# Expert weights and a layer's C spread over the partitions by DMA instead of by matmul, in a two-layer Mamba and MoE kernel on eight cores

## The chip, the cores and the metric

The kernel runs on the 8 cores of one Trainium2 chip. Each core computes 128 of the 1024 output tokens (batch element b = core // 2, half = core % 2); there is no traffic between cores. The metric is the time of one execution in microseconds (us), that of the slowest core. Engines: TensorE (PE), VectorE (DVE), ScalarE (ACT), GpSimd (POOL) and SyncE (SP), which issues nearly all DMAs.

## What is computed

Two layers. Each has a gated selective scan over the context, and a mixture of experts on the running x. Cut to what matters:

```python
def ssm(ctx, z, ...):                        # per batch element, L = 256 steps, DI = 256 channels, 16 states
    u = silu(causal_conv4(in_proj_w @ ctx) + conv_b)
    dt_lo, B, C = split(x_proj_w @ u)        # 8, 16, 16 rows
    delta = softplus(dt_proj_w @ dt_lo + dt_proj_b)
    state[t] = state[t-1] * exp(delta[t] * A) + delta[t] * u[t] * B[t]
    y[t] = sum_n(state[t] * C[t]) + D * u[t]
    return y * silu(z)

x = x + tanh(g_xattn[i]) * ssm(ctx, layernorm(x))
xn = layernorm(x)
w = top2_weights(router(xn))                 # layer 0: 14 experts of 176 units and a shared one of 352; layer 1: 16 of 128 and 256
x = x + tanh(g_ffn[i]) * (sum_e w[e] * down_e(silu(gate_e(xn)) * up_e(xn)) + shared(xn))
```

All experts are computed for all tokens; the weight of an expert that is not chosen is zero.

## The kernel before, in words

**States.** The 16 states of a layer's scan are taken in 8 units of two; units 0 to 7 are layer 0 (whole sequence), 8 to 15 layer 1 (both halves of the channels apart, only the core's own 128 tokens read). For a unit TensorE spreads two rows of B over all partitions (`brep`, a matmul of a selector with `bstack`), VectorE multiplies with delta*u (`bmul`) and scans (`scan`, `half_scan`), ScalarE makes the decays. C is spread by TensorE (`crep`), copied by ScalarE to `c_now` (`ccopy`), and GpSimd multiplies (`cmul`). In layer 0 TensorE sums the units in PSUM (`sum`); in layer 1 GpSimd adds them into `acc`.

**First FFN (layer 0).** 11 pieces of 256 hidden units, each for two token tiles or two halves of the units: 22 steps k. In step k TensorE computes gate and up (`gate_up`), ScalarE the tanh, VectorE silu and `hidden`; then the hidden units, which lie on partitions, must be multiplied with the weight of their expert for each token (`weigh`): GpSimd does it for steps 2 to 18, VectorE for 19 to 21. The down product (`down`) follows three steps later. For `weigh` the router's weights are turned (`cw_turn`) and split into three bf16 parts, which VectorE, ScalarE and GpSimd make in turn; then, for every step, TensorE spreads them with a 0/1 matrix `expert` (`cw_rep`), and ScalarE copies them to `cw_now` (`cw_copy`). The units 8 to 15 of layer 1's scan run in the steps 3 to 19 of this FFN.

**Second FFN (layer 1).** 9 pieces, for the core's own 128 tokens. Each weight is split into a high and a low part: ScalarE copies the high part (`hi`), GpSimd subtracts (`lo`). Pieces 0 to 5 are split in the steps 3, 6, 9, 12, 15 and 18 of the first FFN, piece 6 at its end, 7 and 8 in the second FFN. The high part takes the place of the first FFN's raw piece, so it waits for that piece's last use.

**Order.** `order()` writes one list of steps by hand; each engine runs through it and takes its own. Every engine works in program order, and waits on semaphores. SyncE's DMAs are one queue in program order: small inputs, six raw pieces of layer 0, 11 down pieces, `expert`, six raw pieces of layer 1 (L670 to L676), then it waits until the early tiles are free (L678 to L682) and loads five raw pieces of layer 0 and three of layer 1 in their place; then nine down pieces of layer 1, each after a down product.

## Time and profile before

| | |
|---|---|
| median of 3 runs | 154.06 us (153.5 to 154.12) |
| the profiled execution | 153.74 us |
| its span, slowest core (4) | 151.8 us; other cores 150.9 to 151.7 |
| PE busy | 134.3 us (89% of the span) |
| DVE busy | 123.2 us (81%) |
| ACT busy | 88.5 us (58%) |
| POOL busy | 93.7 us (62%) |
| DMA | 18.23 MB |

The span runs from the first to the last instruction of the core; 1.94 us of the execution lie outside of it. The page's second part cuts the span into 40 slices of 3.8 us:

```profile
PEclk9996555599999999999999999999999999999999
DMA  5789999999500009998201102202202000000001
```

A digit is tenths: of full speed for the clock that TensorE was granted, of busy time for the DMA engines. The DMA engines work up to 41 us and again from 57 to 72 us. Stages: projections and convolution up to 18 us; first scans (units 0 to 7) up to 47; gate, norm and router up to 62; first FFN with the scans of layer 1 up to 119; gate and norm of layer 1 up to 127; second FFN up to 149.

### The profile page before, as it was taken

The numbers are of one execution on the slowest core, as the hardware profiler recorded it, in microseconds if no ns is written. First come the engines' busy times: TensorE is split into PE (matmuls) and PEld (weight loads), VectorE is DVE, ScalarE is ACT, GpSimd is POOL, SyncE is SP. The second block draws the span as 40 slices with busy tenths as digits, with TensorE's granted clock in tenths as the row PEclk, the third lists the DMA queues.
The fourth block names the chain that finished last, engine by engine and source line by source line (L and its number), as shares of the span: only waits on it lengthen the run. The fifth ranks groups of instructions, "written<-read, shape, count | busy, mean of one in ns | idle before, by whom it ended". The sixth has DMA issues, their size and how long they took to land.

```text
span 151.6 us, 2391 instructions; the slowest of 8 cores (150.9 to 151.8 us)
## 1 busy us (share of the span) xinstructions
PE 134.3 (89%) x663; PEld 96.3 (64%) x663; DVE 123.2 (81%) x278; ACT 88.5 (58%) x202; POOL 93.7 (62%) x87
## 2 busy tenths in 40 slices
PE   6986575998797599989999999999999988999992
PEld 1452332453243398758887888888999535888892
DVE  0598999999998799998989889889845882868652
ACT  3269999969690122665947666684743322694540
POOL 4003357767682730285799998899899801099950
PEclk9996555599999999999999999999999999999999
DMA  5789999999500009998201102202202000000001
GB/s 140 146 267 349 315 244 319 318 318 385 211 8 0 0 13 275 268 305 321 70 18 54 69 6 69 69 0 69 69 4 69 0 0 2 4 0 0 2 0 35
DMA packets 7500, 18.23 MB, mean 120 GB/s; under 512 B 1088, under 2 KB 1856, under 8 KB 7488
## 3 DMA queue, kind: packets, MB, share of 16 engines
q1 hardware_dynamic: 7344, 17.96, 38.4%
q10 hardware_dynamic: 144, 0.13, 0.3%
q8 instruction: 5, 0.08, 0.2%
q14 instruction: 7, 0.06, 0.1%
HBM read 17.96 MB, written 0.13 MB: 119 GB/s over the span
## 4 chain that ended last, share of the span: by engine, by line
PE 60%; DVE 14%; ACT 10%; issue 7%; DMA 4%; POOL 3%; SPq 1%; DVEq 0%; ACTq 0%; POOLq 0%
PE ps_gu L1172 20%; PE ps_out L1213 9%; PE ps_gu L1187 7%; PE ps_out L1229 4%; PE ps_out L1087 4%; DMA ctx_t<-ctx_in 4%; ACT ps_decay L917 2%; PE ps_b L1043 2%; PE ps_b L1187 2%; PE ps_t L1247 2%; POOL wide_hl L715 2%; DVE state L1628 1%; DVE state L1641 1%; PE ps_b L1059 1%; PE ps_out L1070 1%
## 5 line engine op out<-in xcount | busy, mean ns | idle before, releaser
L1172 PE MATMUL ps_gu<-xn_next,wide_raw 128*128 128x256 f32 (+1 forms) x224 | 42.6, 338 | 0.5 <-ACT xn_next L816 0.5
L1172 PEld LDWEIGHTS ps_gu<-xn_next,wide_raw 128*128 128x128 f32 x224 | 35.0, 191 | 3.7 <-ACT xn_next L816 0.7
L995 ACT ACTIVATE th<-ps_gu 128x256 f32<-128x256 f32 x29 | 11.1, 384 | 26.9 <-PE ps_gu L1172 22.2
L715 POOL TENSOR_TENSOR wide_hl<-wide_raw,wide_hl 128x1024 fp32r<-128x1024 f32 x9 | 21.3, 2371 | 3.8 <-ACT wide_hl L816 3.0
L645 POOL TENSOR_TENSOR state<-state,c_now 128x1024 f32<-128x1024 f32 (+1 forms) x9 | 17.9, 1994 | 7.7 <-DVE state L1641 7.7
L1213 PE MATMUL ps_out<-down_w,hid 128*128 128x256 f32 x88 | 22.5, 384 | 0.0
L1653 DVE TENSOR_TENSOR_SCAN state<-ps_x,state 128x512 f32<-128x512 f32 x16 | 19.6, 1223 | 0.5
L1694 DVE SCALAR_TENSOR_TENSOR th<-th,ps_gu 128x256 f32<-128x256 f32 x29 | 12.1, 417 | 7.1 <-ACT th L995 6.9
L1213 PEld LDWEIGHTS ps_out<-down_w,hid 128*128 128x128 f32 x88 | 15.2, 190 | 2.1 <-issue 0.2
L1641 DVE TENSOR_TENSOR_SCAN state<-ps_decay,state 128x1024 f32<-128x1024 f32 x7 | 15.9, 2278 | 0.0
L733 POOL TENSOR_TENSOR down_lo<-down_w,down_hi 128x512 fp32r<-128x512 f32 x9 | 11.4, 1295 | 7.0 <-DVE cw L1588 7.0
L902 ACT ACTIVATE ps_x<-delta,a_neg 128x255 f32<-128x255 f32 x32 | 14.0, 474 | 0.9 <-DVE state L1653 0.8
L723 POOL TENSOR_TENSOR hid<-hid,z_normed 128x256 f32<-128x256 f32 x17 | 12.2, 729 | 2.8 <-ACT z_normed L816 2.0
L917 ACT ACTIVATE ps_decay<-delta,a_neg 128x255 f32<-128x255 f32 x32 | 13.3, 469 | 0.5 <-DVE state L1641 0.5
L1087 PE MATMUL ps_out<-state,const 128*128 128x512 f32 x24 | 12.1, 628 | 0.5 <-POOL state L645 0.5
L1648 DVE TENSOR_TENSOR state<-du,ps_b 128x512 f32<-128x512 f32 x16 | 10.8, 676 | 0.0
L816 ACT ACTIVATE wide_hl<-wide_raw 128x1024 fp32r<-128x1024 f32 x9 | 9.5, 1052 | 0.0
L776 POOL TENSOR_TENSOR acc<-acc,state 128x512 f32<-128x512 f32 x7 | 8.9, 1271 | 0.5
L1603 DVE TENSOR_TENSOR hid<-ps_gu,th 128x256 f32<-128x256 f32 x20 | 8.5, 424 | 0.7
L768 POOL TENSOR_TENSOR state<-state,c_now 128x512 f32<-128x512 f32 x7 | 8.9, 1272 | 0.0
L1187 PE MATMUL ps_gu<-wide_hl,xn_hi 128*128 128x512 f32 x28 | 7.9, 404 | 0.5 <-issue 0.5
L1087 PEld LDWEIGHTS ps_out<-state,const 128*128 128x128 f32 x24 | 4.6, 209 | 5.7 <-issue 4.3
(208 smaller groups left out, 247.1 us busy)
## 6 DMA issues: line engine op xcount, KB each, us to landing
wide_raw<-wide_in SPq DMA_DIRECT2D x20, 512.0 KB, 11.4
down_w<-down_in SPq DMA_DIRECT2D x20, 256.0 KB, 13.1
expert<-expert_in SPq DMA_DIRECT2D x1, 704.0 KB, 14.0
pack<-pack_in SPq DMA_DIRECT2D x2, 273.0 KB, 7.1
conv_w<-conv_in SPq DMA_DIRECT2D x2, 133.0 KB, 3.9
x<-x_in SPq DMA_DIRECT2D x1, 256.0 KB, 3.7
ctx_t<-ctx_in ACTq DMA_DIRECT2D x1, 129.5 KB, 3.3
ctx_t<-ctx_in SPq DMA_DIRECT2D x1, 129.5 KB, 5.5
```

What stands on the lines that cost most here:

```text
L645: return ops.tensor_tensor(states, states, c.broadcast_to([P, halves.stop - halves.start, 2, L]), ALU.mult)
L715: nc.gpsimd.tensor_tensor(wide_hl[:, j, 0], wide_raw[:, j, 0], wide_hl[:, j, 1].bitcast(F32), ALU.subtract).then_inc(wide_lo_done, 1)
L723: nc.gpsimd.tensor_tensor(hid[:, i % HID_PLACES], hid[:, i % HID_PLACES], cw_now[:, n % 2], ALU.mult).then_inc(hid_by_pool, 1)
L902: ins = nc.scalar.activation(ps_x[:, i * L + 1:(i + 1) * L], delta[:, 1, h, 1:L], ACT.Exp, scale=a_neg[:, 1, n:n + 1])
L917: ins = nc.scalar.activation(ps_decay[g % 2][:, o + 1:o + L], delta[:, 0, h, 1:L], ACT.Exp, scale=a_neg[:, 0, n:n + 1])
L1087: mm = pe.matmul(ps_out[0][:], ident, unit(g)[:, :, i], start=False, stop=False)
L1172: mm = pe.matmul(gu_bank(arg)[:, out_cols], wide_raw[:, j, 1, first:first + P], xn_next[:, d, tokens], start=(d == 0), stop=(d == NH - 1))
L1187: mm = pe.matmul(gu_bank(arg)[:], xn, w, start=(i == 0), stop=(i == len(prods) - 1))
L1213: mm = pe.matmul(ps_out[tile][:, 0:D], hid[:, arg % HID_PLACES, at:at + P], down_w[:, j, blk * D:(blk + 1) * D], start=(j == blk == 0), st ...
L1641: nc.vector.tensor_tensor_scan(s, a[:], s, 0.0, ALU.mult, ALU.add).then_inc(scan_done, 1)
L1653: nc.vector.tensor_tensor_scan(s, ps_x[:], s, 0.0, ALU.mult, ALU.add).then_inc(scan_done, 1)
L1694: nc.vector.scalar_tensor_tensor(out=th[:, arg % HIDS], in0=th[:, arg % HIDS], scalar=1.0, in1=gu_bank(arg)[:, 0:PIECE], op0=ALU.add, op1= ...
```

## The change

- The expert weights go another way. The turned weights (16 x 256, float32) are copied once to SBUF (`cw_t`), stored by SyncE to a DRAM tensor `cw_far`, and for each of the steps 2 to 21 SyncE issues one to four DMAs that read one row of it for many partitions, into one of four places of `cw_now`. `cw_rep`, `cw_copy`, `cw_rest`, the three bf16 parts, the matrix `expert` and its load are gone. For steps 19 to 21, ScalarE copies a place into PSUM for VectorE (`cw_place`).
- C of layer 1 (16 x 128) is stored to `c_far` and spread by two DMAs, of eight rows each, to `c_more` and `c_now`; the latter waits until unit 7 is weighted. `crep` and `ccopy` of units 8 to 15 are gone. `rest` gets a place of its own, so the late loads no longer wait for B's split.
- Two raw pieces of layer 1 are loaded ahead of the down pieces and split in the first scans, behind `cmul` of units 1 and 3; their high parts lie in the free places 9 and 10. Pieces 2 to 5 are split in the steps 6, 9, 12, 15.
- D*u of layer 1 (`weigh_u(1)`) is computed by GpSimd ahead of its list, and `factors` runs behind scan 1 instead of 2.

Cut to its core:

```diff
-GATE_UNIT = 2
+GATE_UNIT = 1
...
-SPLIT_AT = (3, 6, 9, 12, 15, 18)
+SPLIT_AT = {2: 6, 3: 9, 4: 12, 5: 15}
+
+EARLY_SPLIT_AT = {1: 0, 3: 1}
+HIGH_PLACES = {0: 9, 1: 10}
...
-CW_FIRST = {7: 5, 19: 18}
-CW_AT = {4: 2, 5: 3, 6: 4, 19: 19, 20: 20, 21: 21}
-CW_AT.update({k: k - 1 for k in range(7, 19)})
-
-SCAN_STEP, CREP_STEP = 3, 5
+WEIGH_FIRST = {7: 5, 19: 18}
+WEIGH_AT = {4: 2, 5: 3, 6: 4, 19: 19, 20: 20, 21: 21}
+WEIGH_AT.update({k: k - 1 for k in range(7, 19)})
+
+CW_PLACES = 4
+
+SCAN_STEP = 3
...
         o.append(("cmul", g))
+        if g in EARLY_SPLIT_AT:
+            o.extend([("hi", (1, EARLY_SPLIT_AT[g])), ("lo", (1, EARLY_SPLIT_AT[g]))])
...
+        cw_now, cw3 = (z_normed[:, 0], z_normed[:, 1], z_silu[:, 0], z_silu[:, 1]), z_pick
+
+        def cw_parts(i):
+
+            j, out = FFN[i][1], []
+            for blk, tokens, cols in parts_of(i):
+                for f0, f1, e in segments(0, j):
+                    f0, f1 = max(f0, blk * P) - blk * P, min(f1, (blk + 1) * P) - blk * P
+                    if f0 < f1:
+                        out.append((slice(f0, f1), cols, e, tokens))
+            return out
+
+        def cw_place(i):
+            return (i - UNWEIGHED[-1] - 1) % CW_PLACES
+
+        def cw_spread(i):
+
+            return 16 * sum(len(cw_parts(m)) for m in range(UNWEIGHED[-1] + 1, i + 1) if cw_place(m) == cw_place(i))
...
             for j in range(EARLY_PLACES):
                 raw(0, j)
+            for j in HIGH_PLACES:
+                raw(1, j)
             for j in range(NP[0]):
                 down(0, j)
-            load(expert[:], expert_in, expert_s)
             for j in range(EARLY_PLACES):
-                raw(1, j)
+                if j not in HIGH_PLACES:
+                    raw(1, j)
+
+
+            sp.wait_ge(proj_copied, 2)
+            sp.dma_start(c_far, rest[2 * GRP + NS:3 * GRP, 1, OWN:L]).then_inc(c_stored, 16)
+            sp.wait_ge(c_stored, 16)
+            for n, place in enumerate((c_more, c_now)):
+                if n:
+                    wait_weighted(sp, LAST_UNIT)
+                half = c_far[n * NQ:(n + 1) * NQ].rearrange("n l -> (n l)").unsqueeze(0).broadcast_to([P, NQ * OWN])
+                sp.dma_start(place[:].rearrange("p a b -> p (a b)"), half).then_inc(c_s[n], 16)
...
-            sp.wait_ge(b_split, 2)
...
+            def down_next(j):
 
                 sp.wait_ge(down_done, NH * (j + 1))
                 down(1, j)
+
+            sp.wait_ge(cw_turned, 1)
+            sp.dma_start(cw_far, cw_t[:]).then_inc(cw_stored, 16)
+            sp.wait_ge(cw_stored, 16)
+            for i in range(UNWEIGHED[-1] + 1, FIRST[1]):
+                if i % 2 and i >= 7:
+                    down_next((i - 7) // 2)
+                before = i - CW_PLACES
+                if before in BY_POOL:
+                    sp.wait_ge(hid_by_pool, BY_POOL.index(before) + 1)
+                for rows, cols, e, tokens in cw_parts(i):
+                    weights = cw_far[e:e + 1, tokens].broadcast_to([rows.stop - rows.start, tokens.stop - tokens.start])
+                    sp.dma_start(cw_now[cw_place(i)][rows, cols], weights).then_inc(cw_s[cw_place(i)], 16)
+            down_next(NP[1] - 1)
...
+            weigh_u(1)
...
-                act.wait_ge(gu_psum, NH * (j + 1))
-                copy(wide_hl[:, j, 1], wide_raw[:, j, 0]).then_inc(wide_hi_done, 1)
+                if j not in HIGH_PLACES:
+
+                    act.wait_ge(gu_psum, NH * (j + 1))
+                copy(high(j), wide_raw[:, j, 0]).then_inc(wide_hi_done, 1)
...
-                    copy(cw_t[:], cw_bank).then_inc(cw_high, 1)
-                    act.wait_ge(cw_rest_done, 1)
-                    copy(cw_t[2 * GRP:], cw_rest[2 * GRP:, 0]).then_inc(cw_mid, 1)
-                elif what == "cw_copy":
-                    n = BY_POOL.index(arg)
-                    act.wait_ge(cw_rep_psum, arg - 1)
-                    wait(act, hid_by_pool, n - 1)
-                    copy(cw_now[:, n % 2], cw_bank).then_inc(cw_copied, 1)
+                    copy(cw_t[:], cw_bank[0:GRP // 2]).then_inc(cw_turned, 1)
+                elif what == "cw_place":
+
+                    n = BY_VECTOR.index(arg)
+                    act.wait_ge(cw_s[cw_place(arg)], cw_spread(arg))
+                    wait(act, hid_by_vector, n)
+                    copy(cw_bank, cw_now[cw_place(arg)]).then_inc(cw_placed, 1)
...
-                elif what == "cw_rep":
-                    pe.wait_ge(cw_split, 1)
-                    pe.wait_ge(expert_s, 16)
-                    pe.wait_ge(c_copied, copies[0])
-                    cw_taken()
-                    j = FFN[arg][1]
-                    for blk, tokens, cols in parts_of(arg):
-                        first = (j * CHUNKS + blk) * P
-                        mm = pe.matmul(cw_bank[:, cols], expert[:, first:first + P], cw_t[:, tokens], start=True, stop=True)
-                    mm.then_inc(cw_rep_psum, 1)
-                    reps[0] = arg
...
-                    for t in range(NH):
-                        three = [P, 3, ne]
-                        ins = nc.vector.scalar_tensor_tensor(out=cw_group(t, 0, ne), in0=e[:, t].unsqueeze(1).broadcast_to(three),
-                                                             scalar=0.5, in1=mk[:, t].unsqueeze(1).broadcast_to(three),
-                                                             op0=ALU.add, op1=ALU.mult)
-                    ins.then_inc(cw_ready, 1)
+                    nc.vector.scalar_tensor_tensor(out=cw3[:, :, 0:ne], in0=e, scalar=0.5, in1=mk, op0=ALU.add,
+                                                   op1=ALU.mult).then_inc(cw_ready, 1)
```

`wait_weighted(sp, LAST_UNIT)` waits for the last product of GpSimd and VectorE with C in layer 0.

## Rows read from the trace of the kernel before

**Rows 1.** The page, part 4: the chain that ended last, by engine.
```profile
PE 60%; DVE 14%; ACT 10%; issue 7%; DMA 4%; POOL 3%; SPq 1%; DVEq 0%; ACTq 0%; POOLq 0%
```

**Rows 2.** Timeline of VectorE, first scans: start, duration, instruction, tiles.
```profile
32.53 1.19 DVE L1628 TENSOR_TENSOR state<-du,ps_x 128x1024 f32<-128x1024 f32 x1
```

**Rows 3.** Windows view: length, busy us of PE, PEld, DVE, ACT, POOL; clock, DMA.
```profile
66.11:119.33 53.22, 53.09 (x301) 44.91 (x301) 45.53 (x77) 32.72 (x81) 47.37 (x41) 1.00 0.24 77
```

**Rows 4.** Waits of VectorE from 66 to 111 us: total us, times, longest.
```profile
DVE th L1694 <- ACT th L995: 3.2, 10, 0.4
```

**Rows 5.** The page, part 5: the high and the low part of a piece; busy, mean ns.
```profile
L715 POOL TENSOR_TENSOR wide_hl<-wide_raw,wide_hl 128x1024 fp32r<-128x1024 f32 x9 | 21.3, 2371 | 3.8 <-ACT wide_hl L816 3.0
...
L816 ACT ACTIVATE wide_hl<-wide_raw 128x1024 fp32r<-128x1024 f32 x9 | 9.5, 1052 | 0.0
```

**Rows 6.** Timeline of GpSimd, units 6 and 7 (the first starts 3.31 us behind unit 5's).
```profile
42.69 3.72 POOL L645 TENSOR_TENSOR state<-state,c_now 128x512 f32<-128x512 f32 x3 [0.96 <-DVE state L1641]
```

**Rows 7.** Timeline of TensorE, first scans; in brackets idle time before, and its releaser.
```profile
26.73 0.61 PE L1059 MATMUL ps_out<-bstack,sel 128*128 128x256 bf16 x2 [1.03 <-ACT c_now L816]
...
28.84 3.16 PE L1087 MATMUL ps_out<-state,const 128*128 128x512 f32 x4
31.84 0.38 PE L1059 MATMUL ps_x<-bstack,sel 128*128 128x256 bf16 x2
```

**Rows 8.** Timeline of TensorE in core 1: the same first sum.
```profile
27.93 2.15 PE L1087 MATMUL ps_out<-state,const 128*128 128x512 f32 x4
```

**Rows 9.** Timeline of VectorE in core 0: the product of unit 5.
```profile
31.72 1.22 DVE L1628 TENSOR_TENSOR state<-du,ps_x 128x1024 f32<-128x1024 f32 x1 [0.23 <-PE ps_x L1059]
```

**Rows 10.** Timelines of ScalarE, TensorE, GpSimd, TensorE: the first spread expert weights.
```profile
62.03 0.38 ACT L816 ACTIVATE cw_t<-ps_t 128x256 bf16<-128x256 f32 x1 [0.51 <-PE ps_t L1237]
...
65.98 0.27 PE L1059 MATMUL ps_t<-bstack,sel 128*128 128x128 bf16 x2 [0.43 <-ACT z_normed L816]
...
67.76 0.73 POOL L723 TENSOR_TENSOR hid<-hid,z_normed 128x256 f32<-128x256 f32 x1
...
68.63 1.10 PE L1213 MATMUL ps_out<-down_w,hid 128*128 128x256 f32 x4
```

**Rows 11.** Issue to landing: by tile (down_w, x_own), and DMA view (sel; KB, us).
```profile
DMA to landing us min/median/max: 2.4/13.0/14.9
...
DMA to landing us min/median/max: 1.7/1.7/1.7
...
sel<-sel_in SPq DMA_DIRECT2D x1, 8.0 KB, 6.3
```

**Rows 12.** SyncE's late issues; windows of 2 us (last two: DMA share, GB/s).
```profile
54.88 4.82 SPq L653 DMA_DIRECT2D wide_raw<-wide_in  x8
...
70.00:72.00 2.00, 2.00 (x11) 1.69 (x10) 1.70 (x2) 0.73 (x4) 1.03 (x1) 1.00 0.83 328
72.00:74.00 2.00, 2.00 (x11) 1.57 (x10) 1.85 (x4) 2.00 (x6) 0.73 (x1) 1.00 0.21 35
```

**Rows 13.** Timeline of TensorE: step 6, step 15 whole, starts of 16 and 21.
```profile
69.68 1.95 PE L1172 MATMUL ps_gu<-xn_next,wide_raw 128*128 128x256 f32 x8
...
96.04 1.89 PE L1172 MATMUL ps_gu<-xn_next,wide_raw 128*128 128x256 f32 x8
97.77 0.38 PE L1059 MATMUL ps_b<-bstack,sel 128*128 128x256 bf16 x2
97.98 0.27 PE L1247 MATMUL ps_t<-cw_t,expert 128*128 128x256 bf16 x1
98.09 1.03 PE L1213 MATMUL ps_out<-down_w,hid 128*128 128x256 f32 x4
98.96 0.28 PE L1059 MATMUL ps_t<-bstack,sel 128*128 128x128 bf16 x2
99.07 1.95 PE L1172 MATMUL ps_gu<-xn_next,wide_raw 128*128 128x256 f32 x8
...
113.76 1.95 PE L1172 MATMUL ps_gu<-xn_next,wide_raw 128*128 128x128 f32 x16
```

More of the change, by code:

```diff
@@ L185, in order @@
         slots.setdefault(k + 2, []).append(("cmul", NQ + p))
-    for j, k in enumerate(SPLIT_AT):
+    for j, k in SPLIT_AT.items():
         slots.setdefault(k, []).extend([("hi", (1, j)), ("lo", (1, j))])
@@ L281, in wait, with build @@
         eng.wait_ge(sem, value)
[L284 removed]
+def build(nc, x_in, ctx_in, conv_in, pack_in, wide_in, down_in, row_in, const_in, sel_in, cw_far, c_far, out):
     with ExitStack() as stack:
@@ L347, in build @@
         cw = sb("cw", [P, 1, EXPERTS[1] + 1])
-        cw_t = sb("cw_t", [P, L], BF16)
-        expert = sb("expert", [P, NP[0] * CHUNKS * P], BF16)
+        cw_t = sb("cw_t", [GRP // 2, L])
         lg = sb("lg", [P, NH, 32])
@@ L397, in build @@
         sel_s = sem("sel_loaded")
-        expert_s = sem("expert_loaded")
+        c_stored = sem("c_stored")
+        c_s = [sem(f"c_spread{n}") for n in range(2)]
+        cw_stored = sem("cw_stored")
+        cw_s = [sem(f"cw_spread{n}") for n in range(CW_PLACES)]
         x_s = sem("x_loaded")
@@ L507, in build, with high @@
         down_done = sem("down_done")
+        def high(j):
+            return wide_hl[:, HIGH_PLACES[j], 0] if j in HIGH_PLACES else wide_hl[:, j, 1]
         def pk(y, name):
@@ L556, in c_bank @@
         def c_bank(g):
-            return ps_out[1][:, 0:2 * L] if g < NQ else ps_t[:, 2 * OWN:4 * OWN]
+            return ps_out[1][:, 0:2 * L]
         def halves_done(g, h):
@@ L686, in _ @@
                 raw(1, j)
-            for j in range(NP[1]):
+            def down_next(j):
                 sp.wait_ge(down_done, NH * (j + 1))
                 down(1, j)
+            sp.wait_ge(cw_turned, 1)
[11 more added lines that the diff above has]
+            down_next(NP[1] - 1)
             sp.wait_ge(x_added, NH + 1)
@@ L790, in _ @@
                     softplus_rest(pool, nc.gpsimd, arg)
-                elif what == "skip":
-                    weigh_u(arg)
                 elif what == "lo":
@@ L927, in _ @@
                         wait_weighted(act, arg - 2)
-                    copy(c_now[:, arg % 2, 0:cols], c_bank(arg)).then_inc(c_copied, 1)
+                    copy(c_now[:, arg % 2], c_bank(arg)).then_inc(c_copied, 1)
                 elif what == "decay":
@@ L1181, in _ @@
                         pe.wait_ge(wide_lo_done, j + 1)
-                        prods = [(xn[:, d], wide_hl[:, j, w, d * 2 * PIECE:(d + 1) * 2 * PIECE])
-                                 for xn, w in ((xn_hi, 1), (xn_hi, 0), (xn_lo, 1)) for d in range(NH)]
+                        prods = [(xn[:, d], w[:, d * 2 * PIECE:(d + 1) * 2 * PIECE])
+                                 for xn, w in ((xn_hi, high(j)), (xn_hi, wide_hl[:, j, 0]), (xn_lo, high(j))) for d in range(NH)]
                     for i, (xn, w) in enumerate(prods):
@@ L1757 @@
     row = np.arange(P) % GRP
-    owner = np.concatenate([np.full(f1 - f0, e) for j in range(NP[0]) for f0, f1, e in segments(0, j)])
     shared = {
@@ L1764 @@
                                  halves(f1("router_w").T).reshape(P, -1)], 1),
-        "expert": ((np.arange(P)[:, None] >= GRP) & (row[:, None] == owner[None, :])).astype(ml_dtypes.bfloat16),
         "sel": ((np.arange(P)[:, None] >= GRP) & (row[:, None] == np.arange(2 * NS)[None, :])).astype(ml_dtypes.bfloat16),
```

76 lines of the change are left out of this document (23 added, 53 removed).

## The prediction

> **What bounds the kernel now.** I read the page's part 4 first: the chain of work that ended last is 60% TensorE, 14% VectorE and 10% ScalarE [rows 1], so each stage has its own limit and has to be read alone. Three stages matter here. In the first scans (about 18 to 47 us) VectorE runs products and scans without a gap: the product of unit 5 starts at 32.53 [rows 2], directly behind the scan before it. From 48 to 62 us a serial chain of short VectorE instructions (norm, router) leads to the transposed expert weights at 62.4. In the first FFN (62 to 119 us) TensorE is busy for 53.09 of 53.22 us, VectorE for 45.53 and GpSimd for 47.37 [rows 3]: TensorE sets the pace, the two others follow closely. VectorE's own idle time between 66 and 111 us, all of it before a silu, is only 3.2 us [rows 4]. The second FFN is TensorE alone, and the change leaves its instructions as they are.
>
> The profiled execution took 153.74 us, with a span of 151.8 on its slowest core; 1.94 us lie around the span. The median of the three runs is 154.06, so 0.3 us are added at the end.
>
> **Part 1, first scans: two splits are added.** Behind the product with C of units 1 and 3, ScalarE now makes a high part (1.052 us each) and GpSimd a low part (2.371 us each) [rows 5]. GpSimd has room: it waits 0.96 us in each unit of 3.31 [rows 6], so each low part makes it 1.4 us late and it has caught up two units later; the second lag is gone by unit 6. The D products of layer 1 (two scalings, some 2 us) now run on GpSimd before unit 0, where it idles; they cost 0.1 us at most. Moving three tiny VectorE instructions by one unit costs nothing, as they still run once.
>
> ScalarE has no such room early. Its first high part stands between the decays of unit 2 and the copy of C for unit 2. TensorE is waiting for that copy (1.03 us idle before 26.73), then does the first sum (3.16 us from 28.84) and the broadcast of B for unit 5, which ends at 32.22 [rows 7]. VectorE needs it at 32.53: the slack is 0.3 us. Back to back a high part takes about 0.95, so without more the product of unit 5 moves by 0.65. What makes it uncertain is TensorE's clock. By the page's line of the granted clock it is at its lower level (0.5, 1.2 GHz) up to 30 us and at 2.4 GHz from there, so it rose inside that sum; in core 1 the rise came earlier and the same sum took 2.15 us [rows 8]; in core 0 VectorE already waits 0.23 us for this broadcast [rows 9]. If the rise stays where it was, half of the shifted work runs at twice the speed and core 4 loses about 0.15; if it moves by as much as the copy, the loss is 0.65; in a core that loses its early rise it is 1 us. Bounds: 0.1 and 1.2; I take **+0.5**. The second high part falls into an idle stretch of ScalarE (it waits 1.6 us before the next copy) and costs nothing; if that cover were gone it would be 1 us.
>
> **Part 2, router.** The combine weights are written once, not in three groups per token tile: one instruction less on the chain, **-0.1**. The chain then loses the split of the transposed weights into three bf16 parts: a VectorE subtraction, a second ScalarE copy and a GpSimd subtraction.
>
> **Part 3, expert weights through DRAM.** Before, the copy of the turned weights starts at 62.03, the spread weights of step 2 are multiplied on GpSimd at 67.76, and the down product of step 2 follows at 68.63 [rows 10]. Now: the copy ends at 62.4 + 0.4 = 62.8. SyncE stores 16 KB to DRAM, waits, then issues two broadcasts for step 2 (its hidden units belong to two owners). No row shows a store in the middle of the kernel; the nearest are the final store (128 KB, 1.7 us to landing) and the quickest load of down weights (256 KB, 2.4 us) [rows 11]. On an empty queue: 62.8 + 0.1 + 1.7 + 0.1 + 0.4 (second issue) + 2.4 = 67.5.
>
> The queue isn't empty. The eight late loads of 512 KB are issued from 54.88, and with one load of 256 KB the transfers end at 72.2 (328 GB/s from 70 to 72, then 35) [rows 12]: 17.3 us. In the changed kernel SyncE no longer waits for B's split of layer 1 but for the last weighted unit, which GpSimd ends at 46.41 [rows 6]. So the same loads start at about 46.4 + 0.5 + 0.1 = 47.0. They are preceded by C's spread (0.52 MB, 1.6 us at 328 GB/s) and no longer followed by the 0.26 MB (0.8 us): they end at 47.0 + 17.3 + 1.6 - 0.8 = 65.1. A small transfer behind large ones waits for them: 8 KB of selectors took 6.3 us [rows 11]. The store thus lands at 65.3, the second broadcast at 65.3 + 0.1 + 0.4 + 2.4 = 68.2, and with 0.73 us for the product [rows 10] the down product of step 2 starts at **69.0**. TensorE itself would be ready sooner: before, it was free at 65.55 and waited 0.43 us for a copy [rows 10]. Without that wait and one spread matmul, gate and up of step 5 start at 65.8 and end, with B's broadcast, at 67.8. It now waits 1.2 us for the weights.
>
> The Trainium skill, DMA: Bandwidth & Descriptors, "Anatomy of one DMA", gives a fixed cost of about 2.0 us for each transfer, heaviest where the target is HBM. By that rule the round trip is an estimated 2.04 + 2.3 us, where the rows give 1.7 + 2.4; the down product would start 0.2 later.
>
> So gate and up of step 6 start at 69.0 + 0.87 = 69.9 against 69.68: **+0.2**, with parts 1 and 2 contained in it.
>
> **Part 4, the steady steps.** One step of TensorE is gate and up 1.73 (96.04 to 97.77), in every second step B's broadcast 0.21, the experts' spread 0.11, the down product 0.87, and in every second step C's spread 0.11 [rows 13]. The 0.11s go. From step 6 to step 21 TensorE took 113.76 - 69.68 = 44.08 us [rows 13]. The change leaves 15 steps of 1.75 + 0.87 (gate and up with their gap to the neighbours) and six broadcasts of 0.21 to 0.22: 39.3 + 1.3 = 40.6. That is -3.46: 17 spreads for experts and six for C (2.5 us), and some 0.9 us of small waits of these spreads for ScalarE's copies. The last spread before the tail gives another -0.11. Together **-3.57**.
>
> This saving is real only if the others keep up. VectorE needs 2.70 us a step in steps 3 to 18 (its spacing where it has no wait), TensorE then 2.73 on average: VectorE follows, with 0.03 to spare. ScalarE loses 17 copies of weights and 8 of C and is no limit. GpSimd: 47.37 busy [rows 3], less one low part (2.37) and the 1.7 us of another that lie in the stretch: 43.3 in 49.7 us. Per two steps in 6 to 17 it needs 5.6 us against 5.46, but begins without the low part of step 3; by hand its product of step 15 is then done 0.4 us before the down product wants it. So nothing is lost, narrowly. Each later broadcast is issued four steps (10.9 us) ahead of its product, behind a wait for GpSimd's product of step i-4 and one for a down product; the loads of down weights queued with them are late by a few us and are first needed at the end of this FFN.
>
> The early place of two raw pieces costs the down weights 3.4 us of queue; they are wanted from 61.8 on, and the page's second part has the queue empty from 42. Earlier late loads gain nothing, since no step waited for them.
>
> **Sum.** +0.2 - 3.57 = -3.4 on the span: 148.4, a profiled execution of 150.4, and a median of **150.7 us**. The tail (gate, norm, second FFN) shifts as a whole.
>
> **The rivals.**
> *A, free round trip.* The loads are out of the queue in time, or the store slips between them: weights in SBUF at 67.0 to 67.5, the down product at 68.2 at most, or TensorE's 67.8. For: the 4.7 MB at 328 GB/s [rows 12] take 14.4 us; with 2 us to the first byte they end at 63.4. Another -0.9: 149.8.
> *B, another engine is the bound in steps 6 to 18.* GpSimd at 5.6 instead of 5.46 for two steps, or VectorE held by small waits at 2.75 a step: 0.3 to 0.8 back, 151.3. Against: only 3.2 us of VectorE's time were idle [rows 4], but they suffice. For: the margins are 0.03 and 0.4 us.
> *C, the first scans lose more.* ScalarE's lateness meets the clock's rise in the slowest core: 1.0 to 1.5 instead of 0.5, 151.4 to 151.7. It counts in full, since loads and router both follow it.
> *D, slower: the experts' store stands behind the late loads for long.* All is serial: loads, store, broadcast, product, down product, gate and up. Each us by which the loads end after 65 is one us of the kernel. It decides against the change from 69.2 on (0.8 us over before needs 4.2 more). If C's path (store, wait, first spread, wait for the last unit) or slower transfers let them end at 73, as at 72.2 before plus 1.6 less 0.8, the down product starts at 76.9: +8.1 - 3.6 = +4.5, 158.6. Against: the wait at 46.4 is the only late one on SyncE.
> The Trainium skill, same page, "Queues, rings and completion order", has each DMA engine consume its descriptors in the order of the ring. By it A's "slips between" is excluded, and D has its mechanism; the trace agrees (6.3 us for 8 KB).
> *E, no effect.* The spread matmuls fill time that TensorE must wait anyway. Against: TensorE has no idle time there [rows 3, 13]. 154.1.
>
> **Numbers.** Forecast 0.46, A 0.17, B 0.10, C 0.10, D 0.11, E 0.06. The range reaches from A with a loss of 0.1 in the scans (149.5) to C with slower broadcasts (1 us): 152.7. About 0.5% (0.8 us) is what a measurement here can tell: faster by more 0.83, within it 0.06, slower 0.11.
>
> **What would show it.** Scans: VectorE's product of unit 5 waits for ps_x between 0.1 and 1 us. Part 3: TensorE waits before the down product of step 2, released by GpSimd, which waited for a DMA; the store lands just after the late loads end (about 65). Part 4: two steps take 5.46 us; no matmul onto ps_t until the second FFN but the transposes; VectorE's waits for tanh go down to almost none. Wrong would be: the loads ending after 68, gaps before down products in steps 10 to 18 released by GpSimd, or scans that end more than 1.2 us late.

## The result, and the profile after

The changed kernel takes 153.23 us in the median of 19 runs, the kernel before 154.17 in 19 runs beside it: ratio **0.9918, 95% interval 0.9895 to 0.994**. The forecast was 150.7 us, a ratio of 0.978. The change is faster, as forecast, but by little more than a third of what was forecast, and 153.23 lies above the range. Some executions of every kernel are longer because half of the chip runs at a lower granted clock; the ratios and their intervals leave them out, the medians quoted beside them do not (153.23 / 154.17 is 0.994). The profiled execution took 153.14 us with a span of 151.3 on its slowest core. The list of cores is the first view to read:

```profile
core 0: 150.1 us, clock 0.943
...
core 2: 147.3 us, clock 0.941
core 3: 150.6 us, clock 0.941
core 4: 148.0 us, clock 0.941
core 5: 150.3 us, clock 0.943
core 6: 151.3 us, clock 0.921
core 7: 147.6 us, clock 0.942
```

Before, all eight cores lay between 150.9 and 151.8. Now one core of each pair (0 of 0/1, 3 of 2/3, 5, 6) takes 150 to 151 and its mate 147 to 148. Other executions of the same kernel have the same picture with other cores: in one of 152.11 us the late ones are 0, 3, 4 and 7, in one of 151.92 us 1, 2, 5 and 6. Half of the cores did what was forecast (148.4) and better; the time is that of the other half.

The page of core 6, chain by engine (beside [rows 1]) and two rows of part 5, shows what is new: the spread weights are waited for, and the down products wait for GpSimd.

```profile
PE 60%; DVE 13%; ACT 12%; issue 6%; DMA 4%; POOL 3%; SPq 0%; DVEq 0%; POOLq 0%
...
L1237 PE MATMUL ps_out<-down_w,hid 128*128 128x256 f32 x88 | 22.7, 386 | 1.8 <-POOL hid L767 1.8
...
L767 POOL TENSOR_TENSOR hid<-hid,z_normed 128x256 f32<-128x256 f32 x9 | 6.5, 727 | 16.7 <-DMA z_normed<-cw_far 16.7
```

Where each core lost it can be read from the same milestones in the timelines of all cores; three cores beside the forecast's own numbers (starts in us):

| milestone | forecast | core 6 | core 3 | core 2 |
|---|---|---|---|---|
| VectorE's product of unit 5 | 33.0 | 33.39 | 32.27 | 32.20 |
| copy to cw_t | 62.4 | 62.81 | 61.66 | 61.61 |
| store landed (first broadcast issued) | 65.3 | 66.38 | 65.22 | 63.91 |
| down product of step 2 | 69.0 | 70.09 | 69.36 | 67.73 |
| gate and up of step 6 | 69.9 | 71.41 | 70.29 | 68.67 |
| gate and up of step 21 | 110.5 | 113.33 | 110.91 | 109.29 |
| second FFN | 124.1 | 126.96 | 126.20 | 122.92 |
| span | 148.4 | 151.3 | 150.6 | 147.3 |

(The forecast's 124.1 is 110.5 + the 13.75 of before - 0.11; from there to the end it is 24.3 to 24.5 us in both kernels.) Three losses stand out, and they strike different cores.

**The scans.** TensorE now waits 1.98 us for the copy of C against 1.03 [rows 7], the 0.95 of a high part, in core 6 as in core 2. The first sum behind it takes 3.62 in core 6, 2.65 in core 2, where the clock rose earlier. Timeline of TensorE, core 6, with the first sum of core 2 below it; then VectorE, core 6:

```profile
27.23 0.61 PE L1096 MATMUL ps_out<-bstack,sel 128*128 128x256 bf16 x2 [1.98 <-ACT c_now L853]
...
29.34 3.62 PE L1124 MATMUL ps_out<-state,const 128*128 128x512 f32 x4
32.75 0.55 PE L1096 MATMUL ps_x<-bstack,sel 128*128 128x256 bf16 x2
...
29.23 2.65 PE L1124 MATMUL ps_out<-state,const 128*128 128x512 f32 x4
...
33.39 1.22 DVE L1637 TENSOR_TENSOR state<-du,ps_x 128x1024 f32<-128x1024 f32 x1 [1.22 <-PE ps_x L1096]
```

VectorE waits 1.09 to 1.22 us for the broadcast of B in cores 1, 6 and 7, 0.39 to 0.69 in 0, 4 and 5, not at all in 2 and 3 (before: 0.23 in core 0 alone, [rows 9]). Core 6 would have begun the product at 32.17 without its wait, core 0 at 32.91: core 0 is late for another reason, since its scans began late (18.23, the others 17.0 to 17.7).

**The round trip.** Timelines of SyncE, GpSimd and TensorE in core 6. The store lands 3.2 us after its issue, the weights 2.8 us after theirs, and TensorE waits 1.77 us:

```profile
63.21 0.33 SPq L724 DMA_DIRECT2D cw_far<-cw_t  x1
66.38 1.26 SPq L734 DMA_DIRECT2D z_normed<-cw_far  x3
...
69.22 0.72 POOL L767 TENSOR_TENSOR hid<-hid,z_normed 128x256 f32<-128x256 f32 x1 [15.66 <-DMA z_normed<-cw_far]
...
67.94 0.38 PE L1096 MATMUL ps_b<-bstack,sel 128*128 128x256 bf16 x2
70.09 1.52 PE L1237 MATMUL ps_out<-down_w,hid 128*128 128x256 f32 x4 [1.77 <-POOL hid L767]
71.41 3.19 PE L1196 MATMUL ps_gu<-xn_next,wide_raw 128*128 128x256 f32 x8
74.44 1.03 PE L1237 MATMUL ps_out<-down_w,hid 128*128 128x256 f32 x4
```

The down product then takes 1.52 us instead of some 1.03, gate and up 3.19 instead of 1.89: the clock fell to its lower level behind that wait (windows of core 6: the last three numbers are the granted clock, 0.50 being 1.2 GHz, the DMA share and GB/s):

```profile
68.00:70.00 2.00, 0.32 (x2) 0.04 (x2) 1.97 (x4) 1.21 (x3) 0.72 (x1) 1.00 0.66 125
70.00:72.00 2.00, 1.91 (x6) 1.61 (x7) 1.64 (x2) 0.04 (x1) 1.01 (x2) 0.66 0.76 132
72.00:74.00 2.00, 2.00 (x7) 1.53 (x6) 0.00 (x0) 0.00 (x0) 1.41 (x2) 0.50 0.66 215
74.00:76.00 2.00, 2.00 (x11) 1.77 (x10) 0.91 (x3) 1.36 (x4) 0.25 (x1) 0.99 0.16 47
```

From step 6 to step 21 core 6 took 41.92 us, cores 0, 2, 3 and 5 took 40.6 each, the others 40.8 or 40.9 (before 44.1).

That the late loads end later in one core of a pair is seen in the GB/s of 58 to 68 us (quarters of a us), core 2 and then core 3. Core 2's late loads fade from 61.5 on and end at 63.5; core 3 goes on at up to 442 and ends near 64.8:

```profile
GB/s 377 377 361 360 295 279 262 246 279 393 393 360 410 279 213 229 197 180 115 135 41 4 0 0 0 0 0 49 90 139 107 172 115 98 90 74 57 217 213 127
...
GB/s 344 377 279 459 311 377 279 360 410 279 311 197 344 377 328 311 426 377 442 397 291 320 160 98 41 16 21 0 0 0 0 0 29 94 94 82 90 4 74 74
```

From its issue to that of the first broadcast, which waits for it, the store took 1.5 to 2.1 us in cores 1, 2, 4 and 7, 2.7 to 3.2 in 0, 3, 5 and 6. In core 5 the broadcast was slow too: 4.1 us from issue to GpSimd's product, 2.8 to 3.3 in the others.

**The tail.** In cores 0, 3 and 5 the stretch from step 21 to the second FFN takes 14.4 to 15.3 us instead of 13.6. Core 3, GpSimd, SyncE, ScalarE and TensorE: GpSimd's product of step 17 frees the place, the last broadcast is issued at 108.16 and is not there until 115.4; ScalarE's copy of it, VectorE's product and the last down product follow.

```profile
107.40 0.73 POOL L767 TENSOR_TENSOR hid<-hid,z_silu 128x256 f32<-128x256 f32 x1
...
108.16 1.24 SPq L734 DMA_DIRECT2D z_silu<-cw_far  x3
...
115.40 0.39 ACT L853 ACTIVATE ps_t<-z_silu 128x256 f32<-128x256 f32 x1 [2.12 <-DMA z_silu<-cw_far]
...
116.46 1.10 PE L1237 MATMUL ps_out<-down_w,hid 128*128 128x256 f32 x4 [1.01 <-DVE hid L1626]
```

### The profile page after: what moved, and what is told of

Read it like the earlier page. It is cut to its first block, busy times and chain, and to the rows that moved or that the text cites. A ratio compares the mean times of both kernels' runs of the same rounds, so it can differ in the third digit from the quotient of the medians.

```text
span 151.3 us, 2256 instructions; the slowest of 8 cores (147.3 to 151.3 us)
## 1 busy us (share of the span) xinstructions
PE 132.3 (87%) x623; PEld 95.7 (63%) x623; DVE 121.7 (80%) x276; ACT 82.6 (55%) x179; POOL 92.4 (61%) x86
## 4 chain that ended last, share of the span: by engine, by line
PE 60%; DVE 13%; ACT 12%; issue 6%; DMA 4%; POOL 3%; SPq 0%; DVEq 0%; POOLq 0%
PE ps_gu L1196 22%; PE ps_out L1237 10%; PE ps_gu L1211 7%; PE ps_out L1253 4%; ACT ps_decay L956 3%; PE ps_out L1124 2%; DMA cw_far<-cw_t 2%; PE ps_b L1211 2%; PE ps_b L1080 2%; PE ps_out L1080 2%; DVE state L1650 2%; POOL wide_hl L760 2%; DMA z_normed<-cw_far 2%; DVE state L1637 1%; PE ps_gu L1056 1%
## 5 line engine op out<-in xcount | busy, mean ns | idle before, releaser
L1196 PE MATMUL ps_gu<-xn_next,wide_raw 128*128 128x256 f32 (+1 forms) x224 | 43.3, 342 | 0.5 <-ACT xn_next L853 0.5
L1196 PEld LDWEIGHTS ps_gu<-xn_next,wide_raw 128*128 128x128 f32 x224 | 36.8, 195 | 4.7 <-ACT xn_next L853 0.7
L1237 PEld LDWEIGHTS ps_out<-down_w,hid 128*128 128x128 f32 x88 | 15.8, 191 | 4.1 <-issue 2.4
L767 POOL TENSOR_TENSOR hid<-hid,z_normed 128x256 f32<-128x256 f32 x9 | 6.5, 727 | 16.7 <-DMA z_normed<-cw_far 16.7
L941 ACT ACTIVATE ps_x<-delta,a_neg 128x255 f32<-128x255 f32 x32 | 13.9, 467 | 3.6 <-DVE state L1662 3.0
L1124 PE MATMUL ps_out<-state,const 128*128 128x512 f32 x24 | 13.1, 675 | 0.4 <-POOL state L664 0.4
L1657 DVE TENSOR_TENSOR state<-du,ps_b 128x512 f32<-128x512 f32 x16 | 10.8, 677 | 0.0
L1096 PE MATMUL ps_b<-bstack,sel 128*128 128x256 bf16 x24 | 5.3, 306 | 2.4 <-POOL bstack L644 1.4
```

The costliest lines, as they stand in the source:

```text
L941: ins = nc.scalar.activation(ps_x[:, i * L + 1:(i + 1) * L], delta[:, 1, h, 1:L], ACT.Exp, scale=a_neg[:, 1, n:n + 1])
L1124: mm = pe.matmul(ps_out[0][:], ident, unit(g)[:, :, i], start=False, stop=False)
L1196: mm = pe.matmul(gu_bank(arg)[:, out_cols], wide_raw[:, j, 1, first:first + P], xn_next[:, d, tokens], start=(d == 0), stop=(d == NH - 1))
L1237: mm = pe.matmul(ps_out[tile][:, 0:D], hid[:, arg % HID_PLACES, at:at + P], down_w[:, j, blk * D:(blk + 1) * D], start=(j == blk == 0), st ...
```

## The experiments

The kernel before takes somewhat different times on different chips (154.2 to 155.4), so each ratio is to the kernel before on the same chip. A "gap" is the time from the copy of the turned weights to GpSimd's product of step 2; a "tail" is the time from gate and up of step 21 to the second FFN.

**One cure at a time.** Three edits of the changed kernel, one for each loss.

*e1_late_raw:* layer 1's last three raw pieces leave the block of late loads.

```diff
+RAW_BEFORE = {8: 6, 10: 7, 12: 8}
...
-            for j in range(EARLY_PLACES, NP[1]):
-                raw(1, j)
...
+                if i in RAW_BEFORE:
+                    raw(1, RAW_BEFORE[i])
```

> The changed kernel with one thing moved: layer 1's raw pieces 6, 7 and 8 (1.5 MB of the 4.2 MB of late loads) are issued before the weights' broadcasts of steps 8, 10 and 12, no longer ahead of the store of the expert weights. Theory (the store stands behind the late loads, and in the slower core of each pair of cores the loads end late): the loads end 5 us earlier, the first product with weights on GpSimd starts at about 67 in all eight cores (now 66.9 in four and 68.5 to 69.2 in the other four), the slowest core's span falls from 151.3 to 149.0 to 149.8, ratio to the kernel before 0.978 to 0.983. Rival (the broadcasts themselves are slow in one core of each pair, whatever stands ahead of them): that product stays at 68.5 or later in four cores and the time stays at 0.990 to 0.994 of the kernel before.

Measured: 0.9864 (0.9811 to 0.9918). The gap is 4.7 to 5.8 us in all cores, where it had been 6.1 to 7.2 in four of them. The cure works, but the time stays above the 0.978 to 0.983 of the theory, since six cores wait 0.7 to 1.2 us in the scans and seven have a tail of 13.9 to 15.8.

*e2_places:* the weights of steps 18 to 21 get places of their own in c_more (free once the first four units of layer 1 have been weighted with it) and are issued earlier, ahead of the last down weights.

```diff
-            return (i - UNWEIGHED[-1] - 1) % CW_PLACES
+            return (i - UNWEIGHED[-1] - 1) % CW_PLACES if i < 18 else CW_PLACES + i - 18
...
-            for i in range(UNWEIGHED[-1] + 1, FIRST[1]):
+            for i in (*range(UNWEIGHED[-1] + 1, 16), 18, 16, 19, 17, 20, 21):
...
```

> The changed kernel with four more places for spread weights: those of steps 18 to 21 go to c_more, which is free after unit 11, and are issued some four steps earlier; the loads of layer 1's down pieces 5 to 8 follow them. Theory (the last broadcasts land too late in the slower cores, since each waits for GpSimd's product four steps earlier and then takes 5 to 6 us): from the start of gate and up of step 21 to the second FFN every core takes 13.6 us (now 13.6 in five cores, 14.4 to 15.3 in three); the slow cores gain 0.8 to 1.6, the slowest 0 to 1, ratio 0.985 to 0.991. Rival (GpSimd or ScalarE are late there of themselves): 14.4 and more stays in some cores, ratio 0.990 to 0.994.

Measured: 0.9867 (0.9816 to 0.9918), tail 13.61 to 13.64 in all eight cores. The lateness of the last broadcasts is thus the whole of the tail's loss: it goes where they are issued earlier.

*e3_hi_later:* ScalarE's first high part goes behind the copy of C for unit 2.

```diff
         o.append(("ccopy", g))
+        if g == 2:
+            o.append(("hi", (1, 0)))
...
```

> The changed kernel with ScalarE's first high part behind the copy of C of unit 2 instead of ahead of it; GpSimd's work is unmoved. Theory (that high part delays the copy, the first sum and B's broadcast of unit 5, on which VectorE waits): VectorE's wait ahead of the product of unit 5 goes from 0.3 to 1.3 us to at most 0.2, all cores gain 0.2 to 1.0, ratio 0.986 to 0.990. Rival (the scans are late for GpSimd's added low part): the wait stays and so does the time, 0.990 to 0.994.

Measured: 0.9925 (0.987 to 0.998). No core waits ahead of the product of unit 5 (31.7 to 32.4); TensorE's wait for the copy is back at 1.04 in core 0. So the wait went as the theory has it, the time as the rival has it: the tail was 14.4 to 16.5 us in six cores of this profile, among them three of the four cores whose mean clock was 0.94.

**All three, and all but one.**

e4_all has the three edits together; each of the next three kernels is e4_all with one of them left out: the moved late loads, the places, the later high part.

> The three edits of the runs before it together. Theory (three separate losses, the rest of the change does what was forecast): all cores end at 146.5 to 148, ratio 0.962 to 0.970. Rival (slow broadcasts in one core of a pair bind whatever is done about the queue and the places): slowest core above 149, ratio 0.975 or more.

Measured for e4_all: **0.9687 (0.9644 to 0.9731)**, median 150.31 us; again as g1_all 0.9687 (0.9595 to 0.978) and as g4_all 0.9699 (0.9635 to 0.9764). This beats both kernels: 3.1% under before, some 2.3% under the changed one (0.9687 / 0.9918). List of cores, then VectorE's first product of the scans in core 7:

```profile
core 0: 147.3 us, clock 0.942
core 1: 147.7 us, clock 0.942
...
core 6: 147.3 us, clock 0.930
core 7: 148.8 us, clock 0.954
...
19.39 1.22 DVE L1645 TENSOR_TENSOR state<-du,ps_b 128x1024 f32<-128x1024 f32 x1
```

The slowest core is now set by something that no cure touched. Core 7's scans begin at 19.39, those of the other seven at 16.92 to 17.52. In g1_all and g4_all one core again begins at 18.9 and 19.3 and is the slowest. Which core it is changes, and why it begins late is open; in the profile of the kernel before the starts are 16.80 to 17.93. In three other cores of e4_all the steps 6 to 21 take 41.2 to 41.4 us, with short waits for GpSimd.

> The kernel with the three edits (e4_all), without the one that moves three raw loads: all eight late loads stand ahead of the store again. Theory (the queue costs in the slower core of each pair): from the copy of the turned weights to the first product on GpSimd four cores take 6.1 us or more and four 4.7 to 5.3 (in e4_all 4.7 to 5.7), slowest core 1.0 to 1.6 us later than in e4_all, ratio 0.976 to 0.981. Rival (the queue is no cause, only the pair's broadcasts): ratio as e4_all, 0.969.

f1_no_late: 0.9866 (0.9766 to 0.9965), above what was expected. The gap is 6.5 to 6.9 again in cores 0, 2 and 3, and the clock fell in cores 2 and 3.

> e4_all without the four more places. Theory (the last broadcasts are late in the slower cores): from gate and up of step 21 to the second FFN 14.3 to 15.5 us in at least three cores against 13.6; ratio 0.976 to 0.982. Rival (with the queue clear these broadcasts are in time): 13.6 in all cores, 0.969.

f2_no_places: 0.9841 (0.9762 to 0.9919), also above, tail 14.0 to 17.1 in seven cores.

> e4_all with ScalarE's first high part again ahead of the copy of C of unit 2. Theory: VectorE waits 0.4 to 1.2 us ahead of the product of unit 5 in most cores, since the low clock of TensorE lasts longer than its late start; slowest core +1.0, ratio 0.974 to 0.977. Rival (the slot costs only what the clock's phase leaves, 0.3 on average): 0.970 to 0.972.

f3_no_hi: 0.973 (0.9662 to 0.9798), between its theory and its rival, with waits of 0.8 to 1.2 us for B's broadcast in four cores.

By the ratios against e4_all's 0.9687, leaving one cure out costs 1.8% for the late loads (2.8 us), 1.5% for the late last broadcasts (2.4) and 0.4% for the high part (0.7). They add up to 3.8%, but leaving out all three, the changed kernel itself, costs 0.9918 - 0.9687 = 2.3%: each strikes other cores, and the slowest core pays only for its own. That is why a single cure showed so little. The intervals of these ratios are 1 to 2% wide. Those of f1_no_late and f2_no_places lie clear of e4_all's (at most 0.9731), but their order is open; that of f3_no_hi takes in e4_all's, so the 0.4% is not shown by the time, only the waits are. The runs f1 to f4 were made on one chip, on which e4_all itself was not run and where the ratio rests on two executions of the kernel before.

**Does TensorE set the pace in the steady steps?** f4_dummy puts one idle matmul of 0.11 us, as long as a spread, ahead of the down products of steps 4 to 15 of e4_all.

```diff
+                    if 4 <= arg < 16:
+                        pe.matmul(ps_t[:, L:2 * L], idle[:, 0:P], idle[:, 0:L], start=True, stop=True)
```

> e4_all with a bf16 matmul of 256 columns, whose result nobody reads, ahead of each of 12 down products (steps 4 to 15), as the removed matmuls that spread the weights were. Theory (TensorE is the bound in these steps): 12 x 0.11 = 1.3 us from step 6 to step 21 in every core (40.6 to about 41.8 us), ratio 0.977 to 0.979. Rival (VectorE, at 2.70 a step, or GpSimd is now the bound and hides them): 0.4 us or less, 0.969 to 0.972.

Measured: 0.9769 (0.9675 to 0.9862). Step 6 to step 21 takes 41.7 in six cores against 40.6: 1.1 us for the twelve of them, which all lie in it and are 1.3 us long. Step by step, against core 2 of e4_all, eleven cost 0.11 each. The twelfth, ahead of the down product of step 5, costs nothing: in e4_all that step takes 2.86 us where its like take 2.59, so TensorE had a small gap there, and it takes 2.74 here. A matmul removed is thus worth its length in all steps but that one, as part 4 assumed. The time itself is too coarse to say so (the interval reaches e4_all's).

```profile
98.68 0.27 PE L1235 MATMUL ps_t<-idle 128*128 128x256 bf16 x1
98.79 1.03 PE L1247 MATMUL ps_out<-down_w,hid 128*128 128x256 f32 x4
```

**Ring or bandwidth?** f5_actq is f1_no_late with the store and the first broadcasts on ScalarE's own DMA queue.

```diff
-            sp.dma_start(cw_far, cw_t[:]).then_inc(cw_stored, 16)
...
+                    act.wait_ge(cw_turned, 1)
+                    act.dma_start(cw_far, cw_t[:]).then_inc(cw_stored, 16)
...
```

> As f1_no_late (the late loads all issued early, as in the changed kernel; the places and the high part's order as in e4_all), but the store of the experts' weights and the broadcasts of steps 2 and 3 are issued from ScalarE's own DMA queue, so they stand in no ring behind the late loads. Theory (order of the ring): from the copy of the turned weights to GpSimd's product of step 2 it takes at most 5.7 us in every core, as in e4_all (f1_no_late had 6.5 to 6.9 in three cores), and the ratio to the kernel before is 0.970 to 0.975. Rival (the late loads take the bandwidth of HBM or of the pair of cores, whatever the ring): one core of each pair still takes 6.5 or more, ratio 0.980 to 0.987.

Measured: 1.0002 (0.9955 to 1.0048). The gap is 5.5 to 8.8 us; five cores take over 6.5. The cleanest number is the store's own time from issue to the first broadcast's: 1.5 to 3.0 us on a queue that holds nothing else, 1.4 to 2.6 in f1_no_late on SyncE's, and 1.42 to 1.47 in every core of e4_all and g1_all, where the loads are out of the way. Core 5 of f5_actq, timeline of ScalarE, then windows (DMA share and GB/s last): the loads are done by about 64, the store a us later.

```profile
62.01 0.33 ACTq L1052 DMA_DIRECT2D cw_far<-cw_t  x1
...
65.03 1.31 ACTq L1058 DMA_DIRECT2D z_normed<-cw_far  x3
```

```profile
62.00:64.00 2.00, 2.00 (x12) 1.74 (x11) 1.94 (x5) 0.87 (x2) 0.00 (x0) 1.00 0.94 383
64.00:66.00 2.00, 2.00 (x11) 1.77 (x10) 1.22 (x1) 0.00 (x0) 0.00 (x0) 1.00 0.09 35
```

So a queue of its own does not get the store past the loads: its place in a ring is not what holds it up. That the busy DMA engines or the memory do is what is left, and which of them no run here separates. The Trainium skill, DMA: Bandwidth & Descriptors, "Issuing engines are not separate DMA queues", has DMAs started by different engines run on the same 16 DMA engines and interleave. The 1.5 to 3.0 us of the store on ScalarE's queue agree with that. The rest of f5_actq's loss is of its own making (SyncE issues the broadcasts of step 4 at the same moment as ScalarE those of step 2, and ScalarE's tanh stands behind three issues), so its total time does not judge the theory; with 1.0002 both the theory's range and the rival's (0.970 to 0.987 together) missed.

**No store at all?** f6_direct is e4_all with the broadcasts read from the SBUF tensor.

```diff
-            sp.dma_start(cw_far, cw_t[:]).then_inc(cw_stored, 16)
-            sp.wait_ge(cw_stored, 16)
...
-                    weights = cw_far[e:e + 1, tokens].broadcast_to([rows.stop - rows.start, tokens.stop - tokens.start])
+                    weights = cw_t[e:e + 1, tokens].unsqueeze(1).broadcast_to([1, rows.stop - rows.start, tokens.stop - tokens.start])
```

> As e4_all, but the broadcasts read the experts' weights from the SBUF tensor itself; the store to DRAM (1.6 to 1.9 us from issue to landing) and its wait are gone. Theory (the store is a third of the round trip and nothing takes its place): copy to GpSimd's product of step 2 takes 2.8 to 3.9 us, less than TensorE needs to be ready for the down product of step 2 (about 67.0 before the clock's effects), slowest core 0.8 to 1.0 us less than in e4_all, ratio 0.960 to 0.965. Rival (a broadcast that reads one partition of SBUF is slower than one from DRAM, some 3 us more for each): 5 us or more, ratio 0.970 or above, with the tail after step 21 longer than 13.65.

Measured: 1.2015 (1.1904 to 1.2126), 186.09 us. A broadcast out of one SBUF partition takes 7.5 us to landing in the median of core 4's 39 (16 to 128 KB each); from 61 to 75 us the core moves 28 GB/s while its DMA engines are 66% busy. DMA view of core 4 for that stretch (DMA share in tenths, then issues with KB and us to landing):

```profile
DMA  0000003897795958988576865486959868795987
GB/s 0 0 0 0 0 0 29 35 32 26 26 32 18 38 56 97 97 29 29 21 26 26 29 26 23 23 38 23 35 18 35 29 21 29 23 35 18 32 29 23
...
z_silu<-cw_t SPq DMA_DIRECT2D x2, 64.0 KB, 11.3
```

The Trainium skill, same page, "Specifications", gives SBUF's side as 16 ports of 32 B at 850 MHz, an estimated 27 GB/s for one of them. Each broadcast here reads a single partition, and the measured 28 is near that; that the port is the limit is argued, no run here shows it. What the run does show is that the detour through DRAM is not a cost to be saved but what makes the spread fast.

**What is the round trip worth now?** g2_no_trip is e4_all with the broadcasts of steps 2 and 3 read from an input and issued ahead of the store; it leaves out the true weights of these two steps.

```diff
+            for i in (2, 3):
+                for rows, cols, e, tokens in cw_parts(i):
+                    weights = down_in[0][0][e:e + 1, tokens].broadcast_to([rows.stop - rows.start, tokens.stop - tokens.start])
+                    sp.dma_start(cw_now[cw_place(i)][rows, cols], weights).then_inc(cw_s[cw_place(i)], 16)
             sp.dma_start(cw_far, cw_t[:]).then_inc(cw_stored, 16)
...
```

> As e4_all, but the broadcasts of steps 2 and 3 read an input that already lies in DRAM and are issued ahead of the store, so nothing waits for the round trip (steps 2 and 3 are thus weighed with other numbers, the work is the same). Theory (the residue of the round trip, a store of 1.43 us to landing and then 2.8 to 3.9 us, still holds the down product of step 2 in every core of e4_all): copy to GpSimd's product 3.0 to 4.2 us instead of 4.6 to 5.7; TensorE becomes the bound of that down product or nearly so; slowest core 1.0 to 1.4 us less, ratio 0.958 to 0.963. Rival (the broadcasts of later steps, now behind the store, or GpSimd's own work take its place): ratio 0.966 to 0.970, as e4_all, with the product of step 4 waiting for its broadcast.

Measured: 0.9712 (0.9643 to 0.9781), no better than g4_all. The gap falls to 3.2 to 3.6 and the down product of step 2 starts at 66.6 to 67.1, where TensorE is ready; then step 4's weights are late instead (timelines of GpSimd and TensorE, core 0):

```profile
72.08 0.72 POOL L779 TENSOR_TENSOR hid<-hid,z_silu 128x256 f32<-128x256 f32 x1 [2.67 <-DMA z_silu<-cw_far]
...
72.95 1.10 PE L1249 MATMUL ps_out<-down_w,hid 128*128 128x256 f32 x4 [0.29 <-POOL hid L779]
```

Core 0 begins its second FFN at 123.36 us, against 123.30 in g1_all and 123.48 in g4_all: what the trip costs at step 2 is given back by step 5. The rival holds; shortening the trip alone gains nothing that these runs could tell.

**Is it the wait that lets the clock fall?** g3_fill is the changed kernel with twelve idle matmuls ahead of the down product of step 2.

```diff
+                    for _ in range(12 if arg == 2 else 0):
+                        pe.matmul(ps_t[:, L:2 * L], idle[:, 0:P], idle[:, 0:L], start=True, stop=True)
```

> The changed kernel with twelve idle bf16 matmuls of 256 columns (some 0.11 us each) ahead of the down product of step 2, where TensorE waits for the weights. Theory (the 1.3 us that core 6 of the changed kernel lost between steps 6 and 21 came from TensorE's clock falling after its wait of 1.77 us): with the wait filled no core takes more than 40.9 from gate and up of step 6 to that of step 21, and the down product of step 3 starts 2.7 us after that of step 2 everywhere; the ratio is 0.984 to 0.991, slightly below the changed kernel's, whose slowest core is often one with a late last broadcast. Rival (the fall has nothing to do with that wait): one or more cores still take 41.7 to 42.2, ratio 0.990 to 0.994.

Measured: 0.9955 (0.9918 to 0.9991), above the ranges of both theory and rival. Step 6 to 21 takes 40.60 to 40.63 in all eight cores, and the down product of step 3 starts 2.6 to 2.7 us behind that of step 2 everywhere. The steps hit, the time did not: the tails of this run are 14.5 to 16.9 us, because the last broadcasts were later still (8.1 us from issue to use in core 2). That filling the wait gains time is therefore not shown, only that it keeps the clock up. Why they are later in one run than in another these runs do not show. Timeline of TensorE, core 2:

```profile
68.44 1.47 PE L1228 MATMUL ps_t<-idle 128*128 128x256 bf16 x12
70.57 1.13 PE L1239 MATMUL ps_out<-down_w,hid 128*128 128x256 f32 x4 [0.66 <-POOL hid L767]
71.54 1.89 PE L1196 MATMUL ps_gu<-xn_next,wide_raw 128*128 128x256 f32 x8
73.26 1.03 PE L1239 MATMUL ps_out<-down_w,hid 128*128 128x256 f32 x4
```

Over the changed kernel, f1_no_late and f5_actq, the clock fell in six cores, all behind a wait there of 1.58 to 3.11 us (in the three of f5_actq TensorE had also waited 1.0 to 1.3 us just before); four others waited 1.71 to 2.50 us and kept it. In these runs no core lost its clock there behind a shorter wait, and such a wait did not always bring the fall.

## Why the prediction was wrong

**Part 4, right in the steady steps.** Forecast 40.6 us from step 6 to 21; 40.6 to 40.9 in the seven cores whose clock held. Two steps take 5.40 us (forecast 5.46), and f4_dummy shows that TensorE is the bound in all but one of them. VectorE's waits for tanh were to fall to almost none; in core 3 the ten small ones [rows 4] are gone, but two others add up to 2.9 us, the longer of them (2.1) behind TensorE's wait at step 2. Rivals B and E are out.

**The step that failed: "Each later broadcast is issued four steps (10.9 us) ahead … So nothing is lost, narrowly" and "The tail … shifts as a whole".** The lead holds in the steady steps, whose waits are none, but not for the last ones: step 21's broadcast is issued at 108.16 in core 3, directly behind GpSimd's product of step 17, and wanted at 113.3. That is 5 us, and it took 7. The reason is that GpSimd weighs step 17 only 7.3 us after its gate and up began (100.15), while step 21, which VectorE weighs, wants its weights 2.4 us after its own (110.91). Four steps (10.8 us) less this difference and the 0.7 us of GpSimd's product leave 5 us. Step 17's own weights still had 9.5 us. The lead is as short in cores 2 and 6. In five of the eight cores the broadcast was there in time. It cost 0.8 to 1.7 us in three cores; e2_places takes exactly this away. The same loss stands in seven cores of e1_late_raw and of f2_no_places (up to 3.5 us) and in all eight of g3_fill. I had counted the lead at the rate of the middle steps and carried it to the end.

**Part 3, the mechanism right, the size short in the slowest core.** The late loads did set the store: forecast landing at 65.3, measured 65.0 to 66.4 in the late core of each pair; broadcast 2.8 to 4.1 against 2.9. But I built it from one core and took its time for all. In the mates the loads faded out by 64.0 and rival A happened (down product at 67.7 to 68.2); the time is that of the others. Rival D's mechanism was there without its size. What I had put at nothing is that TensorE's wait before the down product, forecast at 1.2 us and 1.77 in core 6, can let the clock fall: 0.4 us more for that product and 1.3 for the gate and up behind it. The order of the ring, by which I had excluded that the store slips between the loads, is not what decides: on a queue of its own it waited as well (f5_actq). By the Trainium skill's "Anatomy of one DMA" (DMA: Bandwidth & Descriptors) I had estimated 2.04 us for the store. That section is on transfers that GpSimd issues, and this one is SyncE's: with the loads out of the way it took 1.42 to 1.47 (e4_all, g1_all), and the measurement decides. From GpSimd's product to the down product I had taken 0.73 us; [rows 10] have 0.87, and so it stayed.

**Part 1, size.** Forecast was a wait of 0.5 us within 0.1 to 1.2; it was 1.1 to 1.2 in three cores, at the upper bound, by the clock's late rise that I had named. Core 6 would have begun 0.4 earlier than the core of the forecast, so 0.4 of the 0.7 are left in its time. It was rival C; f3_no_hi brings the waits back, and what they cost the whole kernel (0.4%) is within its interval.

**The sum.** Against the forecast, core 6: +1.1 by the down product of step 2 (0.4 of it from the scans), +0.4 for that product at the lower clock, +1.3 in the steady steps, 0 in the tail, which with rounding is 151.3 - 148.4 = 2.9. Core 3: +0.4 by step 6, 0 in the steady steps, +1.7 in the tail: 150.6 - 148.4 = 2.2. The range failed for the same reason as the forecast: each of its ends had one or two mishaps, while eight cores meet with more of them and the slowest counts. (Rival C's 151.4 to 151.7 should also read 151.2 to 151.7.)

## What to carry to other kernels

When a matmul is replaced by a DMA, TensorE's share of the gain can be summed from rows, but price the first use and the last use on their own: the first stands behind whatever bulk loads run, in whichever core of a pair is served last, and the last has only the lead that its place and the waits ahead of it leave. Forecast the slowest of all cores, not one core; cures of losses that strike different cores show little singly (0.5% or less here) and their worth together (2.3%), so try them together and take them out one by one. Keep bulk loads that nobody awaits out of the way of a small transfer on the path: here that was worth 1.8%, by its ratio as much as any other edit.

## What the runs showed of the hardware

- The two cores of a pair were not served alike: one ended the same loads 0.5 to 2 us later (63.75 and 65.75 in cores 7 and 6 of the changed kernel). By the spans of the cores, which one is late changed from one execution of the same kernel to the next. In g1_all the gap was still 4.6 to 4.8 us in four cores and 5.4 to 5.8 in the others, with the store at 1.4 in all; this rest lies in the broadcast and is unexplained.
- A broadcast of 128 KB out of one partition of SBUF took 9.6 us to landing (f6_direct, core 4), one out of a row of DRAM 3.6 (page of the changed kernel).
- The same TensorE instructions cost 3.19 us instead of 1.89 behind a wait of 1.77 us (core 6 of the changed kernel), and the down product 1.52 instead of 1.03: the fall of the clock cost the length of the stall once more.
